# Four-layer graph network, 2708 nodes: identity on VectorE, earlier aggregation starts, a moved fold and a last head in halves

### What is the reference?

```python
h = relu(layernorm(x)); x = x + relu(h @ w_self.T + (adj @ h[:, 0])[:, None] * w_neigh.sum(1))       # layer 0
h = relu(layernorm(x)); agg = (adj @ h) / max(deg, 1)                                                # layer 1
x = x + relu(concat(h @ W_self + b_self, agg @ W_nb + b_nb) @ W_comb + b_comb)
h = relu(layernorm(x)); keep = the first 64 neighbours of each row; m = (keep @ h) / max(cnt, 1)     # layer 2
x = x + leaky(h @ W_line.T + b_line) + where(cnt > 0, leaky(m @ W_nb.T + b_nb), 0)
h = relu(layernorm(x)); Wh = h @ W[head]; f1 = Wh . a1, f2 = Wh . a2                                 # layer 3, 8 heads of 64
x = x + elu(softmax(where(adj > 0, leaky(f1[:, None] + f2[None, :]), -9e15)) @ Wh)
```

### What was edited?

The identity matrices are no longer made by GpSimd (a memset and a select each) but by VectorE: 32 column memsets, a transpose, a comparison and copies of 32 x 32 blocks onto the diagonal. An unused third identity is dropped. Both aggregations wait for all but the last three projected tiles, and for these three at feature tile 19 of output tile 0. In layer 2 the fold comes after `terms(NT - 4)` and `heads(0)`, and `heads(3)` is put ahead of `terms(NT - 1)`. The last steps of the last head are done in two halves of 11 tiles each, stored one by one, with the short last tile stored from ScalarE's queue.

```diff
         def aggregate_pe(pe, l):
             b0 = NT * (l - 1)
-            pe.wait_ge(S("p_free"), NT * (l + 1))
+            pe.wait_ge(S("p_free"), NT * (l + 1) - 3)
...
                     ins.then_inc(S("g_part"), 1)
-                    pe.wait_ge(S("g_quarters"), l)
-                    pe.matmul(PS[0:LANE, 6 + s, :], fold[:, :], quarters[:, :], start=True, stop=True)\
-                      .then_inc(S("g_mm"), 1)
                     return
                 for j in range(NT):
+                    if isinstance(t, int) and t == 0 and j == NT - 3:
+                        pe.wait_ge(S("p_free"), NT * (l + 1))
...
+            def fold_last():
+
+                pe.wait_ge(S("g_quarters"), l)
+                pe.matmul(PS[0:LANE, 6 + (NT - 1) % 2, :], fold[:, :], quarters[:, :], start=True, stop=True)\
+                  .then_inc(S("g_mm"), 1)
             if l == 1:
                 pipeline(pe, [(0, aggregate)])
+                fold_last()
                 return
...
-                if t == 2:
-                    pe.wait_ge(S("g_t1"), 2 * NT)
+                if t in (2, 3):
+                    pe.wait_ge(S("g_t1"), 2 * NT + t - 3)
...
-            pipeline(pe, [(0, aggregate), (-3, terms)], stop=NT)
+            pipeline(pe, [(0, aggregate), (-3, terms)], stop=NT - 1)
+            aggregate(NT - 1, (NT - 1) % 2)
+            terms(NT - 4, 0)
             pe.wait_ge(S("wt"), loaded(3))
             heads(0)
+            fold_last()
             terms(NT - 3, 1)
             heads(1)
             terms(NT - 2, 0)
             heads(2)
+            heads(3)
             terms(NT - 1, 1)
...
-            for t in range(3, NT):
+            for t in range(4, NT):
                 heads(t)
...
-            store_out(H - 1)
-            sp.wait_ge(S("out"), 32 * H)
+            for c in range(2):
+                t0, t1 = c * GT, min((c + 1) * GT, NT - 1)
+                sp.wait_ge(S("l_x"), H + c)
+                sp.dma_start(out[t0 * P:t1 * P, (H - 1) * O:H * O].rearrange("(t p) c -> p t c", p=P), xs[:, t0:t1, :])\
+                  .then_inc(S("out"), 16)
+            sp.wait_ge(S("out"), 32 * H + 16)
...
-            for m in (ident_f, ident_h, ident_b):
-                pool.memset(m[:, :], 0.0).then_inc(S("zeroed"), 1)
-            pool.wait_ge(S("zeroed"), 3)
-            for m in (ident_f, ident_h, ident_b):
-                pool.affine_select(out=m[:, :], in_=m[:, :], compare_op=ALU.not_equal, fill=1.0,
-                                   base=0, pattern=[[-1, P]], channel_multiplier=1).then_inc(S("ident"), 1)
...
-            act.wait_ge(S("l_norm"), H)
-            act.activation(grown[:, :, :], SB[:, :, 0:O], ACT.Exp).then_inc(S("l_exp"), 1)
+            for c in range(2):
+                part = slice(c * GT, (c + 1) * GT)
+                act.wait_ge(S("l_norm"), H + c)
+                act.activation(grown[:, part, :], SB[:, part, 0:O], ACT.Exp).then_inc(S("l_exp"), 1)
+            act.wait_ge(S("l_x"), H + 1)
+            act.dma_start(out[(NT - 1) * P:N, (H - 1) * O:H * O], xs[0:TAIL, NT - 1, :]).then_inc(S("out"), 16)
...
+            for c in range(LANE):
+                ins = dve.memset(column[:, c:c + 1], float(c))
+            for m in (ident_h, ident_f):
+                ins = dve.memset(m[:, :], 0.0)
+            link(ins)
+            link(dve.transpose(row_of[:, :], column[:, :]))
+            link(dve.tensor_scalar(lane_eye[:, :], column[:, :], row_of[:, 0:1], None, ALU.is_equal))
+            for m in (ident_h, ident_f):
+                for g in range(P // LANE):
+                    lanes = slice(LANE * g, LANE * (g + 1))
+                    ins = dve.tensor_copy(m[lanes, lanes], lane_eye[lanes, :])
+                ins.then_inc(S("ident"), 1)
             project_dve(dve, 0, "first tiles")
...
-            quotients(H - 1)
-            positive(H - 1)
-            finish(H - 1)
...
+            last_quotients(0)
+            last_positive(0)
+            last_finish(0)
+            last_quotients(1)
+            last_positive(1)
+            last_finish(1)
...
-            pe.wait_ge(S("ident"), 3)
+            pe.wait_ge(S("ident"), 2)
```

More of the change, by code:

```diff
@@ L155, in gnn_program @@
         ident_h = carve(Z, 55808, [P], f16)
-        ident_b = carve(Z, 56064, [P], bf16)
         mask = carve(Z, 16384, [2, HALF * P, 2], u8)
@@ L232, in gnn_program @@
         fw_tmp = tmpx
+        column, row_of, lane_eye = tmpx[:, 0:LANE], tmpx[:, LANE:2 * LANE], tmpx[:, 2 * LANE:3 * LANE]
         nf2 = carve(small2, 0, [H, NT], f32)
@@ L942, in _ @@
             pool.memset(tri[:, 0:P], 1.0).then_inc(S("zeroed"), 1)
-            pool.wait_ge(S("zeroed"), 6)
+            pool.wait_ge(S("zeroed"), 3)
             pool.affine_select(out=tri[:, 0:P], in_=tri[:, 0:P], compare_op=ALU.is_ge, fill=0.0,
                                base=0, pattern=[[1, P]], channel_multiplier=-1).then_inc(S("zeroed"), 1)
-            pool.wait_ge(S("zeroed"), 7)
+            pool.wait_ge(S("zeroed"), 4)
             pool.affine_select(out=tri[:, 0:P], in_=tri[:, 0:P], compare_op=ALU.not_equal, fill=1.0 - SPAN,
@@ L956, in _ @@
             pool.memset(pick[:, :, :], 0.0).then_inc(S("zeroed"), 1)
-            pool.wait_ge(S("zeroed"), 8)
+            pool.wait_ge(S("zeroed"), 5)
             pool.affine_select(out=pick[:, :, :], in_=pick[:, :, :], compare_op=ALU.not_equal, fill=1.0,
@@ L970, in _ @@
             pool.memset(tidy[:, :], 0.0).then_inc(S("zeroed"), 1)
-            pool.wait_ge(S("zeroed"), 9)
+            pool.wait_ge(S("zeroed"), 6)
             pool.affine_select(out=tidy[:, :], in_=tidy[:, :], compare_op=ALU.not_equal, fill=1.0,
@@ L1465, in _, with last_quotients, last_positive, last_finish @@
             inverses(H - 1)
-            quotients(H - 1)
-            positive(H - 1)
-            finish(H - 1)
+            def last_quotients(c):
+                part = slice(c * GT, (c + 1) * GT)
+                dve.wait_ge(S("l_rden"), H)
+                dve.tensor_tensor(SB[:, part, 0:O], SB[:, part, 0:O], den[:, part].unsqueeze(2).to_broadcast([P, GT, O]),
+                                  ALU.mult).then_inc(S("l_norm"), 1)
+            def last_positive(c):
+                part = slice(c * GT, (c + 1) * GT)
+                dve.wait_ge(S("l_norm"), H + c)
+                dve.wait_ge(S("xs"), 16 * H)
+                dve.scalar_tensor_tensor(xs[:, part, :], SB[:, part, 0:O], 0.0, xs[:, part, :], ALU.max, ALU.add)\
+                   .then_inc(S("l_pos"), 1)
+            def last_finish(c):
+                part = slice(c * GT, (c + 1) * GT)
+                dve.wait_ge(S("l_exp"), H + c)
+                dve.wait_ge(S("l_pos"), H + c)
+                dve.scalar_tensor_tensor(xs[:, part, :], grown[:, part, :], 1.0, xs[:, part, :], ALU.min, ALU.add)\
+                   .then_inc(S("l_x"), 1)
+            last_quotients(0)
[4 more added lines that the diff above has]
+            last_finish(1)
         @block.tensor
         def _(pe):
-            pe.wait_ge(S("ident"), 3)
+            pe.wait_ge(S("ident"), 2)
             def turn_weights(i, block, k):
```

### Where does the old version spend its time?

How to read it: one execution, slowest core, us unless ns; L and a number is a source line. 1 busy time by engine, 2 the same in 40 slices (tenths; PEclk the granted TensorE clock), 3 DMA queues, 4 the chain that set the end, 5 groups by cost and what they waited for, 6 DMA issues and landing times.

```text
span 1443.6 us, 31812 instructions
## 1 busy us (share of the span) xinstructions
PE 1363.1 (94%) x13438; PEld 908.4 (63%) x13438; DVE 1124.1 (78%) x1949; ACT 729.0 (51%) x660; POOL 15.5 (1%) x30
## 2 busy tenths in 40 slices
PE   6988988899999999999999999899999999999996
PEld 4455666344444444444444444359999999999996
DVE  6676777997453334897777777689999999999996
ACT  5666878222100000222011111498999999999960
POOL 1010000000000000000000000000000000000000
PEclk9999999999999999999999999999999999999998
DMA  7768887564430101222132233654034042240210
GB/s 226 254 188 241 244 230 184 128 151 126 108 123 29 29 25 41 45 51 51 59 88 73 80 102 102 196 181 120 22 82 102 2 101 45 59 101 22 43 41 21
DMA packets 208935, 148.58 MB, mean 103 GB/s; under 512 B 174842, under 2 KB 179176, under 8 KB 204198
## 3 DMA queue, kind: packets, MB, share of 16 engines
q1 hardware_dynamic: 208826, 146.99, 37.5%
HBM read 89.67 MB, written 31.96 MB: 84 GB/s over the span
## 4 chain that ended last, share of the span: by engine, by line
PE 78%; DVE 11%; DMA 4%; issue 4%; ACT 2%; SPq 1%; POOL 0%; DVEq 0%; POOLq 0%; ACTq 0%
PE PS L1616 28%; PE PS L644 25%; PE PS L553 16%; PE PS L673 2%; DVE rows L1330 2%; PE PS L1489 2%; DMA arena<-arena 2%; PE PS L1570 1%; PE PS L1552 1%; PE PS L1574 1%; ACT small L1017 1%; DVE arena L1412 1%; DVE arena L374 1%; DMA rows<-in_adj 1%; DMA wh_rows<-rows 0%
## 5 line engine op out<-in xcount | busy, mean ns | idle before, releaser
L1616 PE MATMUL PS<-arena,rows 128*128 128x130 f16 x7744 | 448.5, 221 | 15.2 <-DVE rows L1330 15.0
L1616 PEld LDWEIGHTS PS<-arena,rows 128*128 128x128 fp8e5 x7744 | 446.9, 98 | 17.0 <-DVE rows L1330 16.4
L1083 ACT ACTIVATE rows<-arena,small 128x2708 int8<-128x2708 f32 x176 | 432.3, 2538 | 11.7 <-DMA arena<-f_rows 7.3
L644 PE MATMUL PS<-rows,arena 128*128 128x512 f16 x1806 | 394.7, 380 | 7.2 <-DVE rows L400 3.4
L644 PEld LDWEIGHTS PS<-rows,arena 128*128 128x128 bf16 x1806 | 175.6, 98 | 218.3 <-DVE rows L400 3.9
L553 PE MATMUL PS<-arena 128*128 128x512 f16 x1320 | 291.6, 381 | 4.7 <-DMA arena<-arena 4.7
L553 PEld LDWEIGHTS PS<-arena 128*128 128x128 f16 x1320 | 128.5, 98 | 158.6 <-issue 9.2
L452 ACT ACTIVATE small<-small 128x1 f32<-128x1 f32 x88 | 17.6, 200 | 346.9 <-DVE small L349 346.8
L1330 DVE SCALAR_TENSOR_TENSOR rows<-rows,small,neigh_code 128x677 int32<-128x677 int32 x176 | 154.3, 919 | 3.4 <-PE PS L1616 2.5
L566 DVE TENSOR_SCALAR arena<-neigh_code 128x2816 bf16 (+1 forms) x44 | 71.2, 1618 | 104.6 <-PE PS L644 104.5
L1333 DVE SCALAR_TENSOR_TENSOR rows<-rows,neigh_code 128x677 int32<-128x677 int32 x176 | 139.8, 858 | 1.9 <-PE PS L1616 1.9
(11 more groups left out here) (173 smaller groups left out, 1063.5 us busy)
## 6 DMA issues: line engine op xcount, KB each, us to landing
rows<-in_adj SPq DMA_DIRECT2D x21, 1354.0 KB, 6.9
arena<-f_rows SPq DMA_DIRECT2D x8, 1408.0 KB, 9.7
self_rows<-arena SPq DMA_DIRECT2D x22, 256.0 KB, 3.1
arena<-self_rows SPq DMA_DIRECT2D x22, 256.0 KB, 2.6
x_rows<-rows SPq DMA_DIRECT2D x22, 256.0 KB, 2.0
h_rows<-arena SPq DMA_DIRECT2D x22, 256.0 KB, 2.0
arena<-h_rows SPq DMA_DIRECT2D x22, 256.0 KB, 3.0
arena<-x_rows SPq DMA_DIRECT2D x8, 704.0 KB, 8.0
```

The lines of the kernel that those rows point to most:

```text
L644: ins = pe.matmul(PS[:, 6 + s, :], blk[:, s, j, :], Y[:, j, part, :], start=j == 0 and part == 0, stop=j == NT - 1)
L1083: act.activation(signs[:, s % SRING, 0:N], frow[h % 2][:, 0:N], ACT.Sign, bias=nf2[:, h, j:j + 1], scale=-1.0).then_inc(S("l_sign"), 1)
L1616: ins = pe.matmul(PS[:, b, c:c + 2 * OC], near8[:, unit(h, part, j) % RING, i * P:(i + 1) * P], piece[:, j].rearrange("p s c -> p (s c)"), ...
```

### How fast was the old version?

| what | before |
|---|---|
| time, median of 3 runs | 1446.39 us |
| the profiled execution, time | 1445.35 us |
| the profiled execution, span | 1443.6 us |
| granted TensorE clock, mean of the span | 0.983 |
| TensorE matmul busy | 1363.1 us (94%) |
| VectorE busy | 1124.1 us (78%) |
| ScalarE busy | 729.0 us (51%) |
| chain that ended last: TensorE, VectorE, DMA | 78%, 11%, 4% |
| TensorE idle ahead of all aggregation products (L644) | 7.2 us |
| TensorE idle ahead of all projections (L553) | 4.7 us |
| TensorE idle ahead of all attention products (L1616) | 15.2 us |

### What happened to the run time?

The edit hardly moved the run time (-0.40%).

| what | before | after |
|---|---|---|
| time, median of 12 runs each, taken in turn | 1446.30 us | 1439.65 us |
| lowest to highest | 1440.16 to 1449.73 us | 1434.41 to 1445.80 us |
| the profiled execution, span | 1443.6 us | 1436.2 us |
| granted TensorE clock, mean of that span | 0.983 | 0.988 |
| TensorE idle ahead of all aggregation products | 7.2 us | 4.0 us |

The ratio is 0.9960, with a 95% interval of 0.9946 to 0.9974: 5.8 us less (3.8 to 7.8). The two spans differ by 7.4 us.

The account below looks back on a forecast made before the run. Each of four changed places was held to be worth only what its own stage waits for. The terms 1.0 + 0 + 3.3 + 0.3 + 1.3 = 5.9 us off 1446.39 us gave 1440.5 us, range 1435 to 1445 us.

Parts of the forecast that it names:

- The second aggregation: Layer 2's aggregation stands 3.38 us until VectorE frees the last projected tile; the loosened wait was counted as 3.3 us.
- The first aggregation: Begins 2.06 us earlier at most, but after three tiles TensorE stands for VectorE's weight terms; counted as 0.
- The end: Second store takes 2.55 us to issue behind the large first; with half the last head already on its way, 1.3 us.
- The start: TensorE's first transposes, with VectorE's identity, could begin at about 9.4 us, not 11.26 us; 1.0 of 1.9 us counted.
- The fold: A head projection fills TensorE's 3.73 us wait for the quarters' copy, but the fold comes no earlier; counted as 0.3 us.

### Why was the prediction right in its sum?

The main cause of the measured 5.8 us is that TensorE begins the second aggregation without standing for the last projected tile. With the two loosened waits alone the kernel took 1439.36 us against 1444.45 us, 4.5 us less (2.7 to 6.2). Finishing and storing the last head in halves brings another 1.3 us by the length of the tail in the traces. These two parts together took 0.9956 of the time before, the whole change 0.9960.

- The second aggregation was put at 3.3 us, the idle time ahead of its first product. The mechanism held, the size was low. The length from the start of layer 2's projections to the start of this aggregation fell by 3.55 us, from 117.52 to 113.97 us. The prediction left out the clock: in four of the five profiled kernels with the old wait, TensorE came back from this stop of 3.4 us at a lower granted clock (0.83 over the next 10 us) and took 1.69 us longer for the same products; in none of the three with the loosened wait, which do not stop there. So the term is worth an estimated 4.9 us (3.55 us and four fifths of 1.69 us), not 3.3 us.
- The first aggregation was put at 0, because TensorE would stand later for VectorE's weight terms. That held: it begins without idle time, does two tiles, and stands 3.88 us where it had stood 1.71 us after three tiles.
- The end was put at 1.3 us. From VectorE's last collection to the end of the span the time fell from 15.7 to 14.4 us, so 1.3 us is what it gave, although VectorE itself needs some 0.5 us longer in halves (11.0 us instead of 10.5 us from that collection to its last result).
- The start was put at 1.0 us, and this is the step that failed. TensorE did begin 2.15 us earlier than in the profile before, at 9.11 us instead of 11.26 us, and the first weight matrix took only 0.25 us of it. But with the identity alone made by VectorE the kernel took 1447.13 us against 1444.45 us (0.7 us faster to 4.0 us slower). The 11.26 us are one execution: in the five profiled kernels with GpSimd's identity and no delay the transposes begin at 10.11 to 11.38 us, so the lead is 1.0 to 2.3 us, and 0.4 to 2.2 us of it are left at the end of the first projection. In the trace with the identity alone 2.2 us of lead was kept to 202 us and 0.5 us was left at 234 us, after a stretch in which TensorE's granted clock was 0.84 instead of 0.93. Nor is the way blocked for a shift of the start: with GpSimd's identity delayed by 8.34 us the kernel ended 9.1 us later (5.5 to 12.7). So the lead is real at the start and not found in the time. Why is open: the lower clock goes with the loss in the one execution with a trace, but over the timed runs the mean granted clock was 0.984 with VectorE's identity and without it.
- The fold was put at 0.3 us. With the changed order alone no change is seen (2.6 us faster to 1.7 us slower). That the fold itself comes no earlier held: it starts 206.71 us after the second aggregation before and after. The 3 us that TensorE no longer stands before the fold it stands later, 2.07 us for the next tile's rows and 2.11 us for VectorE, so the direction of the argument (the head projections hang on VectorE and loads, not on TensorE) held, and its 0.3 us cannot be told from 0. What it missed is the clock: behind the later stop the last 14 head projections take 38.11 us instead of 36.42 us, in both kernels with the new order.

The sum of 5.9 us thus came out for another division than the one forecast: less from the start, more from the second aggregation. That the two misses, 1.0 us not found and an estimated 1.6 us too little, nearly cancel is luck.

### What carries over to other kernels?

An engine that waits for a whole stage to be emptied may need its last pieces only at the end of its first own piece of work: move the wait to where the piece is used. Such a start is worth its idle time only if no later wait in the same stage hangs on another engine; look at the next idle entry of the same engine before counting it. A stop of TensorE that ends a stage costs its length and, in some executions, a stretch at the lower clock behind it (here 1.69 us, in four of five behind a stop of 3.4 us), and a new order can move that stretch to where it costs more. Executions of one kernel lie up to 11 us apart here, more than a small change is worth. A small part should then be judged by a length inside the trace that repeats to 0.01 us, as well as by timed runs; a length that scatters, as the start did by 1.3 us, must not be read from one execution.

### What did the runs show of the hardware?

- GpSimd stands long ahead of its first select of a kernel, while memsets ahead of it run at once: 8.61 us in the kernel before, 9.06 us after, and 7.48 to 9.25 us in all eight kernels. The "GPSIMD Engine Reference" of the Trainium skill (section 2.1, "Instruction dispatch") tells of a load of code of about 6 us at the first call of a freshly loaded routine, with no instruction in the profile. The rows agree in that no instruction fills the stop, and it is longer here; what GpSimd does in it no run here shows.
- VectorE made two 128x128 identities in 3.2 us: 32 memsets of one column in 0.94 us, and eight copies of 32x32 blocks in 1.5 us.
- The twelve executions of the kernel after go from 1434.41 us at a mean granted clock of 0.986 to 1445.80 us at 0.979; the order is not strict, as the one at 0.988 took 1437.90 us.
